# Summing five weighted sines in four VectorE operations, with the first weight moved into the scale of the tanh

### What is the reference?

```python
B, L, DIM, N_HEADS, HEAD_DIM = 4, 1024, 128, 16, 8
FREQS = [31.0, 37.0, 41.0, 43.0, 47.0]
...
sim = jnp.einsum('bhid,bhjd->bhij', q, k) / jnp.sqrt(jnp.asarray(hd, x.dtype))
sim = sim / temp
scores = jnp.zeros_like(sim)
for fi, freq in enumerate(FREQS):
    a = alpha[:, fi][None, :, None, None]
    p = phi[:, fi][None, :, None, None]
    scores = scores + a * jnp.sin(TWO_PI * sim / freq + p)
w = jax.nn.sigmoid(scores)
w = w / (jnp.sum(w, axis=-1, keepdims=True) + 1e-10)
out = jnp.einsum('bhij,bhjd->bhid', w, v)
```

### What does the change do?

At the end of the first stage VectorE turns the table of weights, in place, into one factor and four ratios a head: half the first weight (or half of 1e-25, where the first weight is smaller than that in size) and the other four weights divided by the first. In the score stage the first of the five operations (`tensor_scalar`, wave 0 times weight 0) is gone. The first multiply-add reads wave 1, the ratio 1 and wave 0, and writes the sum; three more follow. The tanh takes its scale from the column with half the first weight, a value per partition in SBUF, where it had the constant 0.5. The counts of the semaphore `sums` go by four a group instead of five, and the sine that overwrites wave 0 waits for the first multiply-add.

```diff
--- before.py
+++ after.py
@@ -29,6 +29,7 @@
 QROWS = 3 * HD0
 KROWS = 6 * HD0
 SROWS = KROWS + 4
+TINY = 1e-25
 MAGIC = 12582912.0
 TURN = 6.283185005187988
 EPS = 1e-5
@@ -107,6 +108,7 @@
         st, mv, sd = sb("pst", [P, NT, 6]), sb("pmv", [P, NT, 2]), sb("psd", [P, 4, NT])
         hn, hT, hsum = sb("hn0", [P, TB, D]), sb("hT0", [P, L]), sb("hsum", [P, 2, B])
         q_sb, res = sb("q_sb", [P, 2, L]), sb("res", [P, NRES, L])
+        ratio = sb("ratio", [P, 5, NBH])
         qp, kp = g.qp, g.kp
         psT = ctx.enter_context(nc.psum_tensor("psT0", [P, 2, QB], F32))
         psq = ctx.enter_context(nc.psum_tensor("psq", [P, 2, QB], F32))
@@ -123,6 +125,7 @@
         x_in = sems(nc, g, *["p_x_in%d" % b for b in range(B)])
         wm_in = sems(nc, g, *["p_wm_in%d" % y for y in range(2)])
         k_out, q_out = g.k_out, g.q_out
+        (ratios,) = sems(nc, g, "p_ratios")
         ps_mod = psv[:, :, 0:6 * B].rearrange("p y (j b) -> p y j b", j=6)
         NLATE = 3
         block = ctx.enter_context(nc.Block())
@@ -512,6 +515,23 @@
                 low(m + 4)
             v.wait_ge(sum_mm, 1)
             nc.vector.tensor_scalar(g.vsum[:], psT[:, 0, 0:B], scale[:, 3:4], None, ALU.add).then_inc(scales, 1)
+            table = g.alpha[:].rearrange("p (n f) -> p n f", f=NF)
+            first, rest_of = table[:, :, 0], table[:, :, 1:]
+            size, kept, least, lead, inv = [ratio[:, k, :] for k in range(5)]
+            v.wait_ge(late_in, 16 * NLATE)
+            nc.vector.scalar_tensor_tensor(out=size, in0=first, scalar=-1.0, in1=first, op0=ALU.mult, op1=ALU.max).then_inc(ratios, 1)
+            v.wait_ge(ratios, 1)
+            nc.vector.scalar_tensor_tensor(out=kept, in0=size, scalar=TINY, in1=first, op0=ALU.is_ge, op1=ALU.mult).then_inc(ratios, 1)
+            nc.vector.tensor_scalar(least, size, TINY, TINY, ALU.is_lt, ALU.mult).then_inc(ratios, 1)
+            v.wait_ge(ratios, 3)
+            nc.vector.tensor_tensor(lead, kept, least, ALU.add).then_inc(ratios, 1)
+            v.wait_ge(ratios, 4)
+            nc.vector.reciprocal(inv, lead).then_inc(ratios, 1)
+            nc.vector.tensor_scalar(first, lead, 0.5, None, ALU.mult).then_inc(ratios, 1)
+            v.wait_ge(ratios, 6)
+            nc.vector.tensor_tensor(rest_of, rest_of, inv.rearrange("p (n o) -> p n o", o=1).to_broadcast([P, NBH, NF - 1]),
+                                    ALU.mult).then_inc(ratios, 1)
+            v.wait_ge(ratios, 7)
             v.wait_ge(scales, 5)
 
         @block.gpsimd
@@ -549,6 +569,7 @@
 def stage_scores0(nc, g):
 
     SC, AC, TC, VC = 5, 10, 1, 1
+    NS = NF - 1
     slot, after = slot_plan()
     PER = GROUPS * BODY
     HALF = (0, P // 2)
@@ -637,7 +658,7 @@
 
                 n = i * BODY + w
                 pool.wait_ge(products, n * GROUPS + (VC + 1))
-                pool.wait_ge(sums, n * (GROUPS * NF) + AC)
+                pool.wait_ge(sums, n * (GROUPS * NS) + AC)
                 prepare((w + 1) % BODY, i * BODY + (w + 1))
 
             prepare(0, 0)
@@ -699,13 +720,14 @@
         @block.scalar
         def _(act):
             act.wait_ge(acc_set, 1)
-
-            def tanh(b, U):
-
-                act.wait_ge(sums, U * NF + (AC + NF))
+            act.wait_ge(acur_set, 1)
+
+            def tanh(b, w, U):
+
+                act.wait_ge(sums, U * NS + (AC + NS))
 
                 act.wait_ge(products, U + (VC + 1))
-                nc.scalar.activation(wt[:], acc[:, b], ACT.Tanh, scale=0.5).then_inc(tanhs, 1)
+                nc.scalar.activation(wt[:], acc[:, b], ACT.Tanh, scale=acur[:, w, 0:1]).then_inc(tanhs, 1)
 
             nc.scalar.activation(credit[:, 8:9], credit[:, 9:10], ACT.Silu).then_inc(silu_loaded, 1)
             with act.Fori(0, NBH // BODY) as i:
@@ -716,12 +738,12 @@
                         act.wait_ge(angle_ready, i * (TILES * PER) + (m + 1))
                         if qh == 0:
 
-                            act.wait_ge(sums, U * NF + (AC - NF + f + 1))
+                            act.wait_ge(sums, U * NS + (AC - NS + max(f, 1)))
                         nc.scalar.activation(wave[:, f, qh, :, :], ps[:, slot[m], :, :], ACT.Sin,
                                              scale=TURN).then_inc(sines, 1)
                         if t == 5:
-                            tanh((u - 1) % 2, i * PER + (u - 1))
-            tanh(1, NBH * GROUPS - 1)
+                            tanh((u - 1) % 2, (u - 1) % PER // GROUPS, i * PER + (u - 1))
+            tanh(1, BODY - 1, NBH * GROUPS - 1)
 
         @block.vector
         def _(v):
@@ -746,15 +768,12 @@
 
                     v.wait_ge(tanhs, U + TC)
                     total = acc[:, u % 2]
-                    for f in range(NF):
+                    for f in range(1, NF):
                         v.wait_ge(sines, i * (TILES * PER) + (TILES * u + 2 * f + 2 + SC))
-                        if f == 0:
-                            nc.vector.tensor_scalar(total, wave[:, f], acur[:, w, f:f + 1], None, ALU.mult).then_inc(sums, 1)
-                        else:
-
-                            v.wait_ge(sums, U * NF + (AC + f))
-                            nc.vector.scalar_tensor_tensor(out=total, in0=wave[:, f], scalar=acur[:, w, f:f + 1], in1=total,
-                                                           op0=ALU.mult, op1=ALU.add).then_inc(sums, 1)
+                        if f >= 2:
+                            v.wait_ge(sums, U * NS + (AC + f - 1))
+                        nc.vector.scalar_tensor_tensor(out=total, in0=wave[:, f], scalar=acur[:, w, f:f + 1],
+                                                       in1=wave[:, 0] if f == 1 else total, op0=ALU.mult, op1=ALU.add).then_inc(sums, 1)
                     if u % GROUPS == 0:
                         evacuate((w - 1) % BODY, i * BODY + w, i)
             first, total = g.den[0:EARLY_ROWS, 0, :], g.den[0:EARLY_ROWS, 1, :]
```

### Where does the old version spend its time?

How to read it: one execution, slowest core, us unless ns; L and a number is a source line. 1 busy time by engine, 2 the same in 40 slices (tenths; PEclk the granted TensorE clock), 3 DMA queues, 4 the chain that set the end, 5 groups by cost and what they waited for, 6 DMA issues and landing times. The chain is left out here.

```text
span 4549.6 us, 90015 instructions
## 1 busy us (share of the span) xinstructions
PE 4176.7 (92%) x31677; PEld 1757.0 (39%) x31677; DVE 3938.8 (87%) x4504; ACT 3673.4 (81%) x4721; POOL 724.1 (16%) x743
## 2 busy tenths in 40 slices
PE   5999999999999999999999999877999999999999
PEld 2333333333333333333333333354555555555555
DVE  6999999999999999999999999955666666666778
ACT  7999999999999999999999999734444444444566
POOL 1100000000000000000000000044444444444400
PEclk7999999999999999999999999868999999999999
DMA  6201011010110101101011011231000000000000
GB/s 246 88 29 40 32 36 37 30 40 31 37 37 31 40 30 37 36 31 40 29 38 35 32 40 47 61 103 33 3 3 2 3 3 3 2 3 3 16 6 15
DMA packets 75780, 160.28 MB, mean 35 GB/s; under 512 B 14221, under 2 KB 35821, under 8 KB 68689
## 3 DMA queue, kind: packets, MB, share of 16 engines
q1 hardware_dynamic: 73590, 154.24, 10.3%
q0 software_dynamic: 2048, 4.21, 0.3%
HBM read 124.51 MB, written 38.04 MB: 36 GB/s over the span
## 5 line engine op out<-in xcount | busy, mean ns | idle before, releaser
L720 ACT ACTIVATE wave<-ps_steps 128x1024 f32<-128x1024 f32 x2560 | 2487.1, 1452 | 2.1 <-PE ps_steps L676 2.1
L756 DVE SCALAR_TENSOR_TENSOR acc<-wave,acur,acc 128x2048 f32<-128x2048 f32 x1024 | 2410.8, 2354 | 50.9 <-ACT wave L720 14.8
L676 PE MATMUL ps_steps<-mrow,kneg 52*128 52x512 bf16 x5120 | 993.8, 385 | 59.4 <-ACT wave L720 50.9
L676 PE MATMUL ps_steps<-mrow,kst 52*128 52x512 bf16 x5120 | 973.0, 377 | 0.0
L676 PE MATMUL ps_steps<-qst,kneg 52*128 52x512 bf16 x5120 | 972.6, 377 | 0.0
L676 PE MATMUL ps_steps<-qst,kst 52*128 52x512 bf16 x5120 | 972.3, 376 | 0.0
L1706 ACT ACTIVATE pr<-ps_s,nb 128x640 f32<-128x640 f32 (+7 forms) x512 | 374.4, 736 | 535.9 <-DVE nb L1753 532.4
L1735 POOL TENSOR_TENSOR pr<-pr,ri 128x640 f32<-128x640 f32 (+7 forms) x512 | 577.4, 1146 | 625.2 <-DVE ri L1758 623.5
L676 PEld LDWEIGHTS ps_steps<-mrow,kneg 52*128 52x128 bf16 x5120 | 245.9, 93 | 1043.5 <-ACT wave L720 1014.8
L1753 DVE TENSOR_REDUCE nb<-ps_s 128x1 f32<-128x640 f32 (+7 forms) x512 | 364.1, 753 | 324.9 <-PE ps_s L1573 324.9
L708 ACT ACTIVATE wt<-acc 128x2048 f32<-128x2048 f32 x257 | 602.6, 2345 | 3.1 <-DVE acc L756 3.1
(11 more groups left out here) (281 smaller groups left out, 2853.7 us busy)
## 6 DMA issues: line engine op xcount, KB each, us to landing
qst<-qs SPq DMA_DIRECT2D x128, 240.0 KB
qst<-qs SPq DMA_DIRECT2D x128, 160.0 KB
qs<-qp SPq DMA_DIRECT2D x20, 768.0 KB, 6.8
qst<-qs SPq DMA_DIRECT2D x128, 80.0 KB
w<-in_w SPq DMA_DIRECT2D x32, 256.0 KB, 6.4
ks<-pr SPq DMA_DIRECT2D x4, 1536.0 KB, 10.1
kst<-ks SPq DMA_DIRECT2D x128, 48.0 KB
kneg<-ks SPq DMA_DIRECT2D x128, 48.0 KB
```

The costliest lines, as they stand in the source:

```text
L676: last = nc.tensor.matmul(ps[:, slot[m], a, :], k, q, start=start, stop=stop, skip_group_check=True)
L720: nc.scalar.activation(wave[:, f, qh, :, :], ps[:, slot[m], :, :], ACT.Sin, scale=TURN).then_inc(sines, 1)
L756: nc.vector.scalar_tensor_tensor(out=total, in0=wave[:, f], scalar=acur[:, w, f:f + 1], in1=total, op0=ALU.mult, op1=ALU.add).then_inc(sum ...
```

### What were the times without the change?

| | |
|---|---|
| median of 3 runs | 4551.84 us (4551.58 to 4552.48) |
| the profiled execution | 4551.52 us, span 4549.6 us |
| TensorE busy | 4176.7 us, 92% of the span |
| VectorE busy | 3938.8 us, 87% |
| ScalarE busy | 3673.4 us, 81% |
| GpSimd busy | 724.1 us, 16% |
| granted TensorE clock, mean | 0.979 of full speed |

### What was expected?

The prediction took ScalarE to bound the score stage, so VectorE's saved 328 us become idle; about 1 us lost at the front against 0.7 us at the end and 1 us in early groups gave 4551 us, range 4536 to 4560.

### Did it help?

New time over old: 1.0051, so slower.

The changed kernel takes 4574.79 us (median of 5 runs, 4574.49 to 4575.97) against 4551.74 us before: ratio 1.0051, 95% interval 1.004 to 1.0062. It is 23 us slower, although VectorE is busy 306 us less (3632.8 instead of 3938.8 us). The profiled execution took 4574.79 us, with a span of 4572.9 us.

What follows compares the result with a forecast made beforehand.

Steps and rivals of the forecast that it cites:

- ScalarE leads, not VectorE, though both are over 98% busy: Score stage: ScalarE, with ten sines and one tanh a group, sets the pace; the sum is ready 1.84 us early.
- The 328 us taken from VectorE turn into idle time: Score stage: dropping the 1.28 us product in 256 groups saves VectorE 328 us, which become its idle time.
- The sum is close to zero: Whole kernel: ScalarE gets no instruction less and small edge effects remain, so 4551 us was predicted; within 0.2%, chance 0.67.
- a rival of 0.05 us each: Tanh in the score stage: a scale column could cost 0.05 us each, giving 4565 us; chance of slower 0.13.
- The strongest way to another side is faster: Score groups: short VectorE stalls may hide in overlapping ScalarE records; 10.80 instead of 10.88 us gives 4531 us; chance 0.2.
- The preparation costs 1.5 us, of which 1 shows: Front, before the score stage: seven small VectorE operations replace one, estimated at 1.5 us, about 1 us showing.
- The end gives 0.7 us: End of score stage: the last tanh waits 3.1 us for the last sum; some 0.7 us can go.
- The early groups give 1 us: First groups of the score stage, where VectorE lags most: they may give back 1 us.

### Why was the prediction wrong?

The main cause of the loss is the scale operand of the tanh. ScalarE sets the pace of the score stage, and an activation whose scale is read from a column of SBUF takes it 0.092 us longer than one with a constant: from tanh to next sine 1.893 us instead of 1.801, in each of 256 groups. With the four VectorE operations kept and only the constant put back (which leaves the first weight out of the sum), the kernel took 4554.5 us beside 4553.75 for the kernel before; with only the column put into the kernel before, 4574.3. This makes 21 of the 23 us. The preparation of the ratios, ahead of the score stage, adds 1.4 us by the trace; the rest, under 1 us, is not assigned.

Point by point:

- *ScalarE leads, not VectorE, though both are over 98% busy.* Right. It was read from one group, whose tanh started 1.84 us after its sum was ready, 10.88 us after the tanh before; over all groups the median slack is 1.74 us and a group takes 10.954 us. The run with four operations and the constant confirms the reading: VectorE is relieved by a whole operation a group, and a group still takes 10.955 us.
- *The 328 us taken from VectorE turn into idle time.* Right: its waits for sines between 400 and 2800 us went from 12.9 to 303.0 us. Its busy time fell by 306 us and not by 328, as the record of the product of 1.28 us began about 0.08 us before the record ahead of it ended (1508.28 and 1498.85 + 9.51 = 1508.36 us), 20 us in all, and the preparation adds 2 us.
- *The sum is close to zero.* This is the step that failed. It counted instructions of ScalarE ("no instruction less") and left out that one of them changed its form, on the engine that sets the end. The prediction did name the column operand, but as a rival of 0.05 us each, a price taken from no row, with 4565 us, and it drew the upper bound of its range below even that, at 4560 us. The size was wrong as well: 0.092 us, of which about 0.082 us a group reached the time.
- *The strongest way to another side is faster, by stalls on VectorE that ScalarE's overlapping records hide.* Wrong. There are hidden stalls: ten steps of 0.903 us, the commonest between sines, and one of 1.801 us make 10.83 us, 0.12 us less than the group took. But with VectorE relieved and the constant kept they were all still there. By the means over the groups 0.10 of the 0.12 us stand at the fourth and fifth sine behind the tanh (0.971 and 0.931 us before, 0.972 and 0.932 with the constant and four operations), whose tiles TensorE makes right behind its product with the result of the tanh. The trace of the kernel before shows what they wait for: wherever the step to the fourth sine is over 0.93 us, in 122 of 247 groups, this sine starts 0.041 us behind the recorded end of the last matmul of its tile, where the three sines ahead of it start on average 1.7 us or more behind theirs. So they are waits for TensorE, though no run removed them. With the slower tanh the two shrank by 0.004 to 0.005 us each, which is nearly all of why 0.092 us on ScalarE became 0.082 us of time.
- *The preparation costs 1.5 us, of which 1 shows.* Too low. It lasted 2.07 us, with 0.55 us for the reciprocal of 128x64 and 0.43 us for the product of 128x256, and 1.4 us showed (1.38 us in the trace of the changed kernel, 1.39 in that of the run with the constant).
- *The end gives 0.7 us.* Wrong: the last tanh waits 3.1 us before and after. The prediction took the 0.7 us between the end of the last sine and the start of the last multiply-add for a backlog that a VectorE with less work would not have. But it is there in both kernels (0.68 us before, 0.67 after): the multiply-add ahead of it starts 0.12 us after the end of the sine that it waits for and lasts 2.35 us, while the last two sines take only 1.83 us more from there.
- *The early groups give 1 us.* Right in size, as far as single executions tell: from the first sine to the end of the last tanh the kernel before took 2811.1 us, the one with four operations and the constant 2810.2. With the column it was 2832.4 us with five operations and 2831.6 with four.

The price could have been read ahead of time, from the kernel before. Its activations, grouped by shape, include several of 128x512 that read PSUM and differ in their operands, and in their function: a copy with constants alone, a relu with a bias column, an identity with a bias and a scale column. Columns: busy us, mean ns of one, idle before:

```profile
L1654 ACT ACTIVATE vt<-ps_side 128x512 f32<-128x512 f32 x62 | 36.8, 593 | 0.0
...
L2079 ACT ACTIVATE gate_low<-tpsr,bcol 128x512 f32<-128x512 f32 x64 | 43.8, 684 | 31.5 <-PE tpsr L2000 31.1
...
L2057 ACT ACTIVATE hT<-tpss,mod 128x512 f32<-128x512 f32 x6 | 4.7, 776 | 0.1
```

593, 684 and 776 ns: about 91 ns for each column. At 257 tanh this makes 23.5 us, and with it the sum would have come to about 4575 us. The Trainium skill, in "ScalarE: Activation LUTs", section "What ACT_TABLE_LOAD costs", says the same: each per-partition pointer operand adds about 93 ns to an activation. By that rule alone, 257 x 0.093 = 24 us would have been an estimate of the loss. The runs agree with it, at 0.092 us for the first column, again 0.092 for a second one, a column of zeros as the bias (1.985 us from tanh to sine), and 0.093 for the sines, of half the size, when their scale was read from a column.

### What carries over to other kernels?

When a change moves work from one engine onto an operand of another, price the operand on the engine that sets the pace, even if the count of its instructions stays the same: here a scale from SBUF in place of a constant cost 0.092 us an activation, 21 us of the 23 that were lost, while 306 us less work on VectorE bought no time that the runs resolve. Find the price in the trace of the kernel before, by grouping the activations by shape and comparing those that differ in their column operands. Where records overlap, take the step from start to start and not the recorded duration.

### What did the runs show of the hardware?

- An activation with one column operand held ScalarE 0.092 us longer, with two 0.184 us longer (1.801, 1.893 and 1.985 us from the start of a tanh of 128x2048 to that of the next sine), and a sine of 128x1024 paid as much (0.904 to 0.997 us from start to start). Instructions that follow each other back to back do not hide it.
- The recorded duration of an activation in such a row says little of what it costs: sines that start 0.904 us apart have a mean duration of 1.45 us, and the mean of the tanh rose by 0.084 us for 0.092 us of real cost.
